# Engine orders, PSUM banks and one normalisation in the tail of an attention and feed-forward kernel

**Trace summary.** The page is one execution under the profiler, slowest core; times in us unless marked ns, Lnnn a source line. Parts: engine busy times, 40 slices in busy tenths (PEclk is TensorE's granted clock), DMA queues, the critical chain, the costliest instruction groups (busy, mean ns, idle before and its releaser), DMA issues.

```text
span 1042.1 us, 25159 instructions
## 1 busy us (share of the span) xinstructions
PE 996.6 (96%) x9625; PEld 672.0 (64%) x9679; DVE 886.3 (85%) x2068; ACT 562.3 (54%) x852; POOL 666.8 (64%) x784
## 2 busy tenths in 40 slices
PE   7888999999999999999999999999999999999875
PEld 6745666666666666666666666666666666666643
DVE  5888887788888988898888988898888988889795
ACT  3644445555655555555555556555555556555444
POOL 3145554557767777777767777777767766565555
PEclk9999999999999999999999999999999999999989
DMA  9425344433334332433334342533333342332201
GB/s 349 142 72 119 54 65 65 65 65 54 70 69 70 72 79 60 80 70 69 70 70 70 72 79 59 81 70 70 70 70 72 64 64 48 49 57 56 43 6 36
DMA packets 221942, 77.19 MB, mean 74 GB/s; under 512 B 202928, under 2 KB 218880, under 8 KB 221312
## 3 DMA queue, kind: packets, MB, share of 16 engines
q1 hardware_dynamic: 221664, 75.54, 35.8%
q10 hardware_dynamic: 160, 0.04, 0.0%
HBM read 22.06 MB, written 4.19 MB: 25 GB/s over the span
## 4 chain that ended last, share of the span: by engine, by line
PE 82%; DVE 6%; issue 2%; POOL 2%; ACT 1%; DMA 0%; POOLq 0%; DVEq 0%; SPq 0%
PE bank L988 29%; PE bank L1039 14%; PE bank L1074 14%; PE bank L1025 8%; PE bank L1057 8%; PE bank L1098 2%; PE bank L1170 2%; PE bank L1160 2%; PE bank L1141 0%; PE bank L1300 0%; PE bank L1259 0%; POOL scores L1633 0%; DVE a_l L2033 0%; PE bank L1245 0%; DVE q_l L1988 0%
## 5 line engine op out<-in xcount | busy, mean ns | idle before, releaser
L1393 ACT ACTIVATE q_h<-bank,vecs 128x512 f16<-128x512 f32 x128 | 87.9, 687 | 198.4 <-PE bank L988 198.3
L2033 DVE SCALAR_TENSOR_TENSOR a_l<-bank,vecs,a_h 128x512 f16<-128x512 f32 x124 | 92.8, 748 | 73.6 <-ACT a_h L1427 73.5
L1074 PE MATMUL bank<-wo_h,a_h 128*128 128x256 f16 x480 | 130.8, 273 | 1.3 <-issue 1.1
L1074 PE MATMUL bank<-wo_h,a_l 128*128 128x256 f16 x480 | 130.8, 273 | 0.0
L1074 PE MATMUL bank<-wo_l,a_h 128*128 128x256 f16 x480 | 130.8, 273 | 0.0
L1633 POOL TENSOR_TENSOR scores<-scores,row_max 128x512 f32<-128x512 f32 x63 | 65.7, 1042 | 92.8 <-DVE row_max L2010 92.8
L1644 POOL TENSOR_TENSOR scores<-scores,row_inv 128x512 f32<-128x512 f32 x63 | 65.7, 1042 | 70.7 <-DVE row_inv L2039 70.6
L1415 ACT ACTIVATE k_h<-bank,vecs 128x512 f16<-128x512 f32 x128 | 87.5, 684 | 38.0 <-PE bank L988 38.0
L2016 DVE SCALAR_TENSOR_TENSOR k_l<-bank,vecs,k_h 128x512 f16<-128x512 f32 x128 | 95.3, 744 | 14.0 <-ACT k_h L1415 13.9
L1057 PE MATMUL bank<-p_T,v_h 128*128 128x128 f16 x1024 | 99.3, 219 | 5.3 <-issue 5.3
L1025 PE MATMUL bank<-k_h,q_h 128*128 128x64 f16 x1024 | 103.0, 193 | 0.5 <-issue 0.4
(11 more groups left out here) (381 smaller groups left out, 3164.2 us busy)
## 6 DMA issues: line engine op xcount, KB each, us to landing
x_ring<-in_x_dram SPq DMA_DIRECT2D x32, 128.0 KB, 2.6
inputs<-in_ctx_dram SPq DMA_DIRECT2D x30, 128.0 KB, 2.2
out_dram<-y_out SPq DMA_DIRECT2D x27, 128.0 KB, 1.7
raw_k<-in_L_xattn_ki_w_dram SPq DMA_DIRECT2D x4, 512.0 KB, 5.7
raw_q<-in_L_xattn_q_w_dram SPq DMA_DIRECT2D x4, 512.0 KB, 10.8
raw_v<-in_L_xattn_vi_w_dram SPq DMA_DIRECT2D x1, 2048.0 KB, 18.3
factors<-f_block SPq DMA_DIRECT2D x112, 16.0 KB, 1.8
x_ring<-in_L_xattn_nq_s_dram SPq DMA_DIRECT2D x1, 1024.0 KB, 10.3
```

What stands on the lines that cost most here:

```text
L1074: mm = pe.matmul(bank_o[:, 0:DIM], a[:, quad % 2, h, s * P:(s + 1) * P], w[:, head * DIM:(head + 1) * DIM], start=h == 0 and i == 0, stop= ...
L1393: act.activation(q_h[:, j % 2, :, half], product_bank(j, "q")[:].rearrange("p (b t) -> p b t", t=SEQ), ACT.Identity, bias=vecs[:, j:j + 1] ...
L2033: dve.scalar_tensor_tensor(a_l[:, (u - 1) % 2, s, :], product_bank(j, "a")[:], value_bias(j), a_h[:, (u - 1) % 2, s, :], ALU.add, ALU.subt ...
```

**Timings so far.**

- median of 3 runs: 1044.06 us (1042.57 to 1048.66)
- profiled execution, time / span: 1044.31 / 1042.1 us
- granted TensorE clock, mean: 0.993
- TensorE busy: 996.6 us (96%)
- VectorE busy: 886.3 us (85%)
- ScalarE busy: 562.3 us (54%)
- GpSimd busy: 666.8 us (64%)

**Computes.**

```python
def mx_linear(x, W, b):
    y = jnp.einsum('btk,ok->bto', mx_quant(x), mx_quant(W))
    return bf16_round(y + b)
...
    x = bf16_round(inputs)
    residual = bf16_round(inputs)
    h = mx_layernorm(x, ln_w, ln_b)
    h = mx_linear(h, W1, b1)          # 256 -> 1024
    h = mx_gelu(h)
    h = mx_linear(h, W2, b2)          # 1024 -> 256
    return bf16_round(residual + h)
...
x = x + xattn(layernorm(x), ctx_2048, ...)
x = x + ffn(layernorm(x), ln_w, ln_b, W1, b1, W2, b2)
```

**Patch.** On TensorE the bias matmuls of blocks 3 and 4 move ahead of the transposes of block 0, the up matmuls of block 4 move ahead of the second late block, and the transposes of blocks 1 and 2 ahead of its down matmuls. The transposes of blocks 1 to 4 alternate between two banks, the down products of blocks 3 and 4 get two other banks, and their down biases are issued ahead of their transposes. ScalarE, GpSimd and VectorE follow with new orders. The first normalisation of blocks 3 and 4 is `x * rstd + (-mean * rstd)` on ScalarE; VectorE computes the shift column.

```diff
@@ -843,10 +843,10 @@
             return ((bank_prep, bank_prep), (banks[2], bank_prep), (banks[0], banks[1]))[0 if d == 0 else 1 + (d - 1) % 2][half]
 
         def d_mid_bank(d):
-            return bank_s if d == 0 else bank_t
+            return bank_s if d % 2 == 1 or d == 0 else bank_t
 
         def d_down_bank(d):
-            return bank_s if d == 0 else bank_ff
+            return k["bank"][2 if d == 3 else 0] if d >= 3 else d_mid_bank(d)
 
         rows_bank = k["bank"][3]
 
@@ -1280,22 +1280,28 @@
                     pe.wait_ge(d_gdone, d + 1)
                     if d == 0:
                         need(pe, out_step, late_a, n_blocks, OUT_STEPS, 1)
+                    if d == 2:
+                        pe.wait_ge(d_hT, len(GROUPS))
                     if d == 1:
-                        pe.wait_ge(d_hT, len(GROUPS))
-                    if d >= 1:
-                        pe.wait_ge(d_gT, d)
+                        pe.wait_ge(d_dn, 1)
+                    if d >= 3:
+                        pe.wait_ge(d_dn, d - 1)
                     for c in range(FC):
                         mm = pe.transpose(d_mid_bank(d)[:].bitcast(BF16)[:, c * P:(c + 1) * P], d_up_of(d)[:, c * P:(c + 1) * P], ident_b[:])
                     mm.then_inc(d_tmid, 1)
 
+                def d_down_bias(d):
+                    if d >= 3:
+                        pe.wait_ge(d_upo, 2 * d + 2)
+                    else:
+                        pe.wait_ge(d_gT, d + 1)
+                    pe.matmul(d_down_bank(d)[:, 0:DIM], ident[:], b2_row[:], start=True, stop=False)
+
                 def d_down(d):
+                    dst = d_down_bank(d)[:, 0:DIM]
+                    if d < 3:
+                        d_down_bias(d)
                     pe.wait_ge(d_gT, d + 1)
-                    if d == 1:
-                        need(pe, out_step, late_b, n_blocks, OUT_STEPS, 1)
-                    if d >= 2:
-                        pe.wait_ge(d_dn, d)
-                    dst = d_down_bank(d)[:, 0:DIM]
-                    pe.matmul(dst, ident[:], b2_row[:], start=True, stop=False)
                     for c in range(FC):
                         mm = pe.matmul(dst, d_act_of(d)[:, c * P:(c + 1) * P], w2T[:, c, :], start=False, stop=c == FC - 1)
                     mm.then_inc(d_fl2, 1)
@@ -1362,22 +1368,25 @@
                 d_turn_in(1)
                 d_up_both(1)
                 d_up_both(2)
+                d_biases(3)
+                d_biases(4)
                 d_turn_mid(0)
                 d_down(0)
                 d_turn_in(2)
-                d_biases(3)
                 d_up_both(3)
+                d_up_both(4)
                 late_turn_mid(late_b, b_quant, bank_ff)
+                d_turn_mid(1)
+                d_turn_mid(2)
                 late_down(late_b, bank_ff)
-                d_biases(4)
-                d_up_both(4)
-                for d in range(1, BLOCKS - 1):
-                    d_turn_mid(d)
-                    d_down(d)
-                d_turn_mid(BLOCKS - 1)
-                d_turn_mid(BLOCKS)
-                d_down(BLOCKS - 1)
-                d_down(BLOCKS)
+                d_down(1)
+                d_down(2)
+                d_down_bias(3)
+                d_down_bias(4)
+                d_turn_mid(3)
+                d_turn_mid(4)
+                d_down(3)
+                d_down(4)
 
 
             @block.scalar
@@ -1457,6 +1466,14 @@
                     act.wait_ge(d_upo, 2 * d + 2)
                     act.activation(d_act_of(d), d_up_of(d), ACT.Gelu_apprx_tanh).then_inc(d_gelu, 1)
 
+                def d_norm(g):
+                    lo, hi = GROUPS[g]
+                    _, mv, rstd = d_sets[0]
+                    act.wait_ge(d_fp, g + 2)
+                    for d in range(lo, hi):
+                        act.activation(d_xb_of(d, d + 1), d_ring(d), ACT.Identity, bias=mv[:, d, 1:2],
+                                       scale=rstd[:, d:d + 1]).then_inc(d_xb, 1)
+
                 def d_up_gelu(d):
                     d_up_out(d, 0)
                     d_up_out(d, 1)
@@ -1532,6 +1549,7 @@
                 late_up_out(0)
                 late_down_out(late_a, bank_s)
                 late_up_out(1)
+                d_norm(2)
                 ff_gelu(late_b)
                 d_hT_out(1)
                 d_up_gelu(1)
@@ -1540,16 +1558,17 @@
                 d_dn_out(0)
                 d_hT_out(2)
                 d_up_gelu(3)
+                d_up_gelu(4)
                 ff_gT(late_b, bank_ff)
+                d_gT_out(1)
+                d_gT_out(2)
                 late_down_out(late_b, bank_ff)
-                d_up_gelu(4)
-                for d in range(1, BLOCKS - 1):
-                    d_gT_out(d)
-                    d_dn_out(d)
-                d_gT_out(BLOCKS - 1)
-                d_gT_out(BLOCKS)
-                d_dn_out(BLOCKS - 1)
-                d_dn_out(BLOCKS)
+                d_dn_out(1)
+                d_dn_out(2)
+                d_gT_out(3)
+                d_gT_out(4)
+                d_dn_out(3)
+                d_dn_out(4)
 
 
             @block.gpsimd
@@ -1789,8 +1808,8 @@
                 g_up(late_b, b_tmp, b_const[2])
                 d_h_rounds(2)
                 g_back(late_b, b_tmp, b_const[2])
+                d_g_rounds(1)
                 result(late_a, late_turn, 1)
-                d_g_rounds(1)
                 d_g_rounds(3)
                 result(late_b, late_turn, 2)
                 for d in range(BLOCKS + 1):
@@ -2113,6 +2132,12 @@
                         dve.tensor_scalar(d_xb_of(d, d + 1), d_ring(d), mv[:, d, 0:1], rstd[:, d:d + 1],
                                           ALU.subtract, ALU.mult).then_inc(d_xb, 1)
 
+                def d_shift_column(g):
+                    lo, hi = GROUPS[g]
+                    _, mv, rstd = d_sets[0]
+                    dve.wait_ge(d_fp, g + 1)
+                    dve.scalar_tensor_tensor(mv[:, lo:hi, 1], mv[:, lo:hi, 0], -1.0, rstd[:, lo:hi], ALU.mult, ALU.mult).then_inc(d_fp, 1)
+
                 def d_inner_stats(g):
                     dve.wait_ge(d_xb, GROUPS[g][1])
                     d_moments(1, g, lambda d: d_xb_of(d, d + 1), d_fa2)
@@ -2233,8 +2258,8 @@
                 d_inner_stats(1)
                 d_stats(2)
                 d_affine(1)
+                d_shift_column(2)
                 d_group_constants(1)
-                d_norm(2)
                 d_inner_stats(2)
                 d_h_quantised(1)
                 late_mid_constants()
@@ -2244,18 +2269,18 @@
                 d_mid_constants(1)
                 d_h_quantised(2)
                 d_mid_constants(2)
-                late_residual(late_a, 1)
                 ff_quantised(late_b, gq_pool, b_tmp, b_const[3], b_quant, gq_done)
                 d_g_quantised(1)
+                d_g_rounds(2)
+                d_g_quantised(2)
+                late_residual(late_a, 1)
                 d_mid_constants(3)
-                d_g_rounds(2)
+                d_mid_constants(4)
                 d_residual(0)
-                d_g_quantised(2)
                 late_residual(late_b, 2)
-                d_mid_constants(4)
+                d_g_rounds(4)
                 d_residual(1)
                 d_g_quantised(3)
-                d_g_rounds(4)
                 d_g_quantised(4)
                 d_residual(2)
                 d_residual(3)
```

**After the run.** Change in run time: -0.27%.

| | before | changed |
|---|---|---|
| median | 1045.29 us (20 runs) | 1042.09 us (20 runs) |
| lowest to highest | 1042.57 to 1048.68 us | 1038.79 to 1046.72 us |
| ratio, 95% interval | | 0.9973 [0.9962, 0.9984] |
| profiled execution, time / span | 1044.31 / 1042.1 us | 1043.62 / 1041.5 us |
| granted TensorE clock, mean | 0.993 | 0.992 |

The changed kernel is faster by 0.27%, about 2.8 us (1.7 to 4.0). In a second comparison, run later, the ratio was 0.9980 [0.9966, 0.9994].

The account below looks back on a forecast made before the run. VectorE was taken as the busiest member of the chain behind the last tile's attention. Gains of 0.6 and 1.5 us summed to 2.1, taken as 2.8 for dodged port waits: 1041.3 us, range 1037.5 to 1045.5.

Parts of the forecast that it names:

- First failed step: VectorE in the tail: block 1's quantisation starts 2.3 us earlier, the last quantisation ends 0.6 us earlier.
- The waits for GpSimd's passes: VectorE's constants beside GpSimd rounding: block 2's end near 1018.1, block 4's lose about 2.4 us.
- Second failed step: Behind the last quantisation: last block's bank and bias ready ahead, last copy about 1.5 us sooner.
- Another 0.7 us: VectorE's port waits behind GpSimd: some may be dodged, so 2.8 us taken over the summed 2.1.
- The normalisation: First normalisation of blocks 3 and 4 on ScalarE: frees 1.46 us of VectorE, counted as no gain.
- The feared slowdown: TensorE: eight bias passes before block 0's transposes take about 7.5 us at half clock; end near 1047 us; slower: chance 0.07.

Follow-up runs that it names:

- the late filler: Changed kernel plus seven unused bfloat16 matmuls of 512 columns ahead of block 3's transposes alone; median 1042.90 us (12 runs), ratio to before 0.9975.

**Why the forecast total was right and its terms were not.**

**The total.** Forecast were 1041.3 us from 1044.06, a gain of 2.8, most likely too little to pass 0.5%. Measured was a ratio of 0.9973, about 2.8 us, faster by less than 0.5%. The tail, which here means the time from the first late block's transposes behind the last head to the end of the span, went from 50.0 to 47.9 us, and to 47.7 in a second profile of the changed kernel. Up to its start the programs are the same. So the profiles show a gain of 2.1 and 2.3 us, within the 1.7 to 4.0 of the first comparison of times.

**The main cause.** GpSimd rounds block 1 ahead of an unrelated late result, and the new TensorE and ScalarE orders have gelu of blocks 3 and 4 ready early enough for VectorE to use this: block 4's gelu ends 28.6 us into the tail, where it ended at 34.9 before. VectorE no longer stands idle 4.42 us for the rounding; its last quantisation ends 1.99 us earlier, counted from the first late transposes. Neither half does it alone. With the swap alone in the kernel before, block 1 started 2.53 us earlier, but VectorE then waited 0.84 us for block 4's late gelu (end at 34.8) and 1.09 us for a copy, and the tail shrank by 0.15 us. With the swap undone in the changed kernel, a wait of 4.43 us was back and the last quantisation came 0.61 us later than before; the tail was 0.87 us shorter only because the stretch behind the last quantisation took 3.25 us in place of 4.68. Together, both parts give 2.1 us. The times agree: their ratios to before were 1.0012 [0.9994, 1.0030] and 0.9998 [0.9978, 1.0018], neither of them clearly faster, against 0.9973 [0.9962, 0.9984] with both (the last two intervals overlap by 0.0006). The banks, the early biases and the new orders were only tried together.

**First failed step: what VectorE gains.** Forecast was a start of block 1's quantisation 2.3 us earlier and a last quantisation 0.6 us earlier. Measured were 3.0 and 2.0 us. The difference is 1.4 us. The normalisation, counted as nothing, is 0.28 of it. The waits for GpSimd's passes were counted at 2.3 us (block 2's constants ending near 1018.1 in place of 1015.8) and 2.4 us (block 4's constants), 4.7 in all, and came to 4.3. Block 2's constants waited for the end of one pass (0.65 us for an operation of 0.18) and not of two, since the ones that follow touch a PSUM bank and ran beside the second (0.20 and 0.18 us). What then waited was the late quantisation with both inputs in SBUF (2.70 in place of 1.22); and at block 4's constants the first operation (0.87 for 0.18) and the residual additions behind them (1.77 and 0.47 for 0.28). The remaining 0.7 us is not shown row by row. The adding of whole durations is the likely cause: from block 1's quantisation to the last one the rows of VectorE add up to 12.1 us without waits, but took 11.2, as rows of 1.21 us that stand back to back often start 1.13 us apart. Such waits also stood in this part before (two additions of 1.10 and 0.93 us in place of 0.28), so that it grew only from 12.6 to 13.6 us. The wait for passes was real, then, but in part other operations paid it than the forecast had, and each term was sized a little against the change.

**Second failed step: the end.** Forecast were 1.5 us from the last block's own bank and early bias. The stretch from the last quantisation to the last copy went from 4.68 to only 4.57 us. The order is worth what was forecast: at full clock this stretch took 3.25 us with the swap undone and 3.26 with filler matmuls, 1.4 less than before. But in the changed kernel the granted clock fell to 0.53 at 1034 to 1036 us, and the down matmuls of the last two blocks took 1.89 and 1.80 us in place of 1.04. With seven matmuls without use in the idle 1.7 us ahead of block 3's transposes the profile shows full clock there and a tail of 46.6 us against 47.7 without them. But in this profile the clock had already stayed up ahead of these matmuls, between 28 and 35 us into the tail, where both profiles of the changed kernel fell to half clock; so that the matmuls were the cause is likely and not shown. Over 12 runs each the medians were 1042.77 without them and 1042.90 with them, in a scatter of 6 us, so the loss of 1.1 to 1.3 us is shown for the profiled executions, and not for the average. Why the clock fell there stays open. The forecast had looked at the clock in the middle of the tail only.

**The two misses cancel.** Summed were 0.6 us up to the last quantisation and 1.5 behind it, 2.1 in all; 2.0 and 0.1 came, again 2.1. Another 0.7 us had been added in case some of VectorE's waits for GpSimd's passes were dodged; of 4.7 us of them 0.4 were, and they are part of the 2.0. The times gave 2.8 us in the first comparison and 2.1 in the second, so the 0.7 that separates the forecast from its own sum is within their scatter and not borne out by either profile. The total is right by luck, and not because its terms were.

**The normalisation.** Nothing was counted for it, since the next link waits for GpSimd. With it put back on VectorE the last quantisation ended 0.28 us later. That is small but not nothing: with the pair on VectorE there is no idle time ahead of the quantisation of blocks 1 and 2, and now VectorE waits there 0.96 us for GpSimd.

**The feared slowdown.** It was that eight bias passes ahead of block 0's transposes at half clock would take 7.5 us and delay everything to 1047 us. They took 4.26 us, as the clock was back at 1010 to 1012 us; in a second profile it stayed up there and they took 3.60. Block 0's transposes came 19.4 us into the tail, 2.0 us later than before, and in the second profile 17.8. This did not reach VectorE, which was busy with its own queue: it started block 1's quantisation 26.5 us into the tail in both. Nor did the last two blocks' up projection come 4 to 5 us late: block 4's gelu ended over 6 us earlier than before.

**What to carry to other kernels.**

A wait of one engine for another is worth its length only if what the engine does next is ready too: before summing, find what the engine would meet at the new, earlier time, here block 4's gelu (0.84 us of waiting with the swap alone). In a tail in which TensorE works in short bursts, look at the granted clock of the last stage as a term of its own. And where two spans differ by less than the runs scatter, read both profiles from the last point at which the programs are the same.

**What the runs showed of the hardware.**

Some VectorE operations and a GpSimd pass exclude each other for whole instructions, and it depends on where VectorE's operands lie. Beside GpSimd passes of 1.91 us these waited: a minimum with both inputs in SBUF (2.70 us for 1.22, ending 1.08 us behind the pass), a residual addition with both inputs in SBUF (1.77 for 0.28), and operations on one tensor of 32 elements with a fixed factor or mask, read from SBUF and written to it (1.84 for 0.18). Those with an operand in a PSUM bank did not (0.20 and 0.18 us at 1017.25 and 1017.36, in the middle of the pass of 1017.16), and neither did a group maximum, which reads one tensor. The timeline of the changed kernel around the first pass over block 3:

```profile
1025.43 1.21 DVE L2176 TENSOR_REDUCE gram_row<-wv_h 128x32 f32<-128x1024 bf16 x1
1025.60 1.91 POOL L1725 TENSOR_TENSOR wk_l<-wk_l,gram_row 128x1024 f32<-128x1024 bf16 x1 [0.98 <-DVE bank L165]
1026.67 0.87 DVE L172 TENSOR_SCALAR gram_row<-gram_row 128x32 int32<-128x32 int32 x1
...
1027.59 1.91 POOL L1730 TENSOR_TENSOR wk_l<-wk_l,gram_row 128x1024 f32<-128x1024 f32 x1
...
1027.88 1.77 DVE L2210 TENSOR_TENSOR inputs<-inputs 128x256 bf16<-128x256 bf16 x1
```

and that of before, where block 2's scaling has its factors in a bank and keeps its 1.21 us beside a pass that also keeps its 1.91:

```profile
1024.37 1.21 DVE L2170 TENSOR_TENSOR wk_h<-wk_h,bank 128x1024 int8<-128x1024 bf16 x1
1024.54 1.91 POOL L1706 TENSOR_TENSOR wk_l<-wk_l,gram_row 128x1024 f32<-128x1024 bf16 x1 [2.99 <-DVE bank L165]
```

It works in the other direction too: GpSimd's pass at 1014.79 shows 2.28 us in place of 1.91 beside the VectorE minimum of 1014.63, whose inputs both lie in SBUF. The Trainium skill, page "SBUF — State Buffer", section "Who interferes with whom", says that "only the shared port pair causes contention, and it's an exclusive lock"; these rows agree, on both sides of the lock. By the same section a VectorE instruction with at most one SBUF input, outside its two-port modes, does not contend. The scaling with its factors in a bank and the group maximum agree. The operations of 32 elements from SBUF to SBUF have one SBUF input too and waited, and no row shows the mode of an instruction.

The half-clock stretch in the middle of the tail is not fixed either. In three profiles of the same order of work, read in windows of 2 us, it stood from about 1007 to 1010 us (changed kernel), not at all (the same kernel once more) and from about 1003 to 1009 (with the late filler, which comes 18 us behind its end). The Trainium skill, page "TensorE: Matmul & The Clock Gate", section "What's actually happening", says that the throttled level is the default and activity releases it; the return to 1.00 behind dense bias matmuls at 1008 to 1012 us agrees.
